# Expert stage: rows, gates and sums turned by VectorE in 32x32 blocks and put together through memory

**Trace summary.** How to read it: one execution, slowest core, us unless ns; L and a number is a source line. 1 busy time by engine, 2 the same in 40 slices (tenths; PEclk the granted TensorE clock), 3 DMA queues, 4 the chain that set the end, 5 groups by cost and what they waited for, 6 DMA issues and landing times. The chain is left out here.

```text
span 1231.6 us, 28610 instructions
## 1 busy us (share of the span) xinstructions
PE 1207.8 (98%) x9923; PEld 989.1 (80%) x9923; DVE 1071.3 (87%) x2075; ACT 919.5 (75%) x1598; POOL 746.1 (61%) x828
## 2 busy tenths in 40 slices
PE   8999999999999999999999999999999999999997
PEld 6787887777888888888888888888888878799976
DVE  7999998997798898987988988988879887889996
ACT  5899998887777777777777777777777776777762
POOL 5677777855476565654654755656646523477773
PEclk9999999999999999999999999999999999999999
DMA  6411111108867777677687677677776776111004
GB/s 155 102 36 30 34 30 32 37 14 196 187 172 176 178 182 175 168 182 176 167 193 177 172 184 176 179 175 174 182 176 165 188 187 177 39 31 31 23 2 137
DMA packets 126414, 160.05 MB, mean 130 GB/s; under 512 B 21016, under 2 KB 59744, under 8 KB 126304
## 3 DMA queue, kind: packets, MB, share of 16 engines
q1 hardware_dynamic: 121472, 156.36, 51.3%
q10 hardware_dynamic: 4832, 2.30, 0.7%
HBM read 152.31 MB, written 6.29 MB: 129 GB/s over the span
## 5 line engine op out<-in xcount | busy, mean ns | idle before, releaser
L1084 POOL TENSOR_TENSOR e_ml<-e_m,e_mh 128x1024 fp32r<-128x1024 f32 x80 | 191.9, 2406 | 146.6 <-ACT e_mh L1241 146.6
L1241 ACT CAST e_mh<-e_m 128x1024 fp32r<-128x1024 f32 x256 | 267.5, 1045 | 6.5 <-DVE e_m L1164 6.5
L1231 ACT ACTIVATE shared<-shared 128x1024 f32<-128x1024 f32 x171 | 173.0, 1012 | 132.2 <-PE shared L1269 130.9
L1173 DVE TENSOR_TENSOR e_ml<-e_m,e_mh 128x1024 fp32r<-128x1024 f32 x176 | 241.9, 1374 | 25.8 <-ACT e_mh L1241 25.8
L1164 DVE TENSOR_TENSOR e_m<-shared,raw 128x1024 f32<-128x1024 f32 x171 | 207.2, 1212 | 54.0 <-ACT shared L1231 54.0
L1284 PE MATMUL e_py<-e_mh,wdl 128*128 128x512 f32 x512 | 202.9, 396 | 0.0
L1283 PE MATMUL e_py<-e_mh,wdh 128*128 128x512 f32 x512 | 202.6, 396 | 0.0
L1287 PE MATMUL e_py<-e_ml,wdh 128*128 128x512 f32 x512 | 160.9, 395 | 0.1
L1267 PE MATMUL shared<-r_xh,wuh 128*128 128x512 f32 x349 | 141.4, 405 | 0.1
L1269 PE MATMUL shared<-r_xl,wuh 128*128 128x512 f32 x349 | 137.9, 395 | 0.0
L1268 PE MATMUL shared<-r_xh,wul 128*128 128x512 f32 x349 | 137.9, 395 | 0.0
(11 more groups left out here) (256 smaller groups left out, 2817.5 us busy)
## 6 DMA issues: line engine op xcount, KB each, us to landing
raw<-gates_scratch SPq DMA_DIRECT2D x512, 256.0 KB, 4.2
x_res<-in_x_dram SPq DMA_DIRECT2D x64, 64.0 KB, 1.8
xcT<-in_ctxT_dram SPq DMA_DIRECT2D x64, 64.0 KB, 1.9
held<-in_ctx_dram SPq DMA_DIRECT2D x32, 128.0 KB, 2.1
raw<-in_L_ffn_W_up_dram SPq DMA_DIRECT2D x4, 512.0 KB, 5.0
raw<-in_L_ffn_W_down_dram SPq DMA_DIRECT2D x4, 512.0 KB, 5.8
gates_scratch<-raw SPq DMA_DIRECT2D x16, 128.0 KB, 2.3
out_dram<-t_res SPq DMA_DIRECT2D x8, 256.0 KB, 2.9
```

Of the source, the lines that this page charges most:

```text
L1084: nc.gpsimd.tensor_tensor(flat(ml[k][:]), flat(m[k][:]), flat(mh[k][:]).bitcast(F32), ALU.subtract).then_inc(m_low[1], 1)
L1173: nc.vector.tensor_tensor(flat(ml[k][:]), flat(m[k][:]), flat(mh[k][:]).bitcast(F32), ALU.subtract).then_inc(m_low[0], 1)
L1231: nc.scalar.activation(flat(pu[k]), flat(pu[k]), ACT.Silu).then_inc(silued, 1)
L1241: nc.scalar.copy(flat(mh[k][:]), flat(m[k][:])).then_inc(m_high, 1)
```

**Starting point.**

| what | value |
| --- | --- |
| time, median of 3 runs | 1233.09 us (1231.79 to 1233.2) |
| the profiled execution: its time, its span | 1233.57 us, 1231.6 us |
| busy PE, PEld, DVE, ACT, POOL | 1207.8, 989.1, 1071.3, 919.5, 746.1 us |
| mean granted TensorE clock | 0.999 of full speed |
| DMA, mean over the span | 130 GB/s |

**Computes.**

```python
x = x + xattn0(layernorm(x), ctx)
x = x + _L0_ffn_ref(layernorm(x), ...)   # this stage
x = x + xattn1(layernorm(x), ctx)        # needs the new x, and its row statistics
x = x + ffn1(layernorm(x))

def _L0_ffn_ref(x, centroids, expert_biases, Ws_up, Ws_down, W_up, W_down):  # E=64, F=64, TOP_K=8
    shared = silu(xf @ Ws_up) @ Ws_down
    aff = xf @ centroids.T
    _, idx = top_k(aff + expert_biases, TOP_K)
    w = sigmoid(take_along_axis(aff, idx, axis=1))
    w = w / (sum(w, axis=-1, keepdims=True) + 1e-08)
    cw = zeros((T, E)).at[arange(T)[:, None], idx].add(w)
    h = silu(einsum('td,edf->etf', xf, W_up))
    y = einsum('etf,efd->etd', h, W_down)
    return shared + einsum('etd,te->td', y, cw)
```

**Patch.** VectorE's transpose turns each 32x32 block by itself, so a whole turn needs the blocks to be moved as well; a store to memory and a load put them in place. Rows: VectorE turns the normalised chunk, ScalarE's queue stores it in four pieces and loads it as one. Sums: VectorE turns `py` straight out of PSUM in place of ScalarE's copy, ScalarE's queue stores and loads. Gates: VectorE turns them, and their store, which was there before as one DMA from SyncE's queue, becomes two. The copies of the turned rows and of the turned gates on ScalarE go away. The normalisation on GpSimd moves from turn 12 to turn 1, its statistics on VectorE from turns 11 and 12 to 0 and 1, the addition of the sums from turn 5 to 8. In turn 2 the `down` products go ahead of the `up` products. The first chunk starts its routing three turns later, and its rows are stored and loaded by SyncE's queue.

```diff
+        self.gT = self.gate.rearrange("p j e -> p (j e)")
+        self.cwF = self.y_rows[0:E]
...
-    def turn_in(self, pe, pt, c):
-        at_least(pe, self.norms.normed, c + 1)
-        at_least(pe, self.g_out, c)
-        for j in range(4):
-            ins = self.nc.tensor.transpose(pt[:, j, :], self.norms.xn[:, j, :], self.cst["ident"][:])
-        ins.then_inc(self.turned, 1)
+    def turn_rows(self, dve, c):
+
+        at_least(dve, self.norms.normed, c + 1)
+        self.nc.vector.transpose(self.x_turned.rearrange("p (b j i) -> p b j i", b=4, j=4),
+                                 self.norms.xn.rearrange("p j (b i) -> p b j i", b=4)).then_inc(self.rows_turned, 1)
+
+    def store_rows(self, sp, c, blocks=range(4)):
+
+        at_least(sp, self.rows_turned, c)
+        at_least(sp, self.x_loaded, 16 * (c - 1))
+        for b in blocks:
+            place = self.x_scratch[32 * b:32 * b + 32].rearrange("i (a r) -> a i r", a=4)
+            sp.dma_start(place, self.x_turned[:, b * P:(b + 1) * P]).then_inc(self.x_stored, 16)
+
+    def load_rows(self, sp, c):
+
+        at_least(sp, self.x_stored, 64 * c)
+        at_least(sp, self.affine, c)
+        at_least(sp, self.turned_out, c)
+        at_least(sp, self.x_low, c)
+        sp.dma_start(self.xs.rearrange("p a r -> p (a r)"), self.x_scratch).then_inc(self.x_loaded, 16)
+
+    def store_sums(self, sp, yT, y_out, c, blocks):
+
+        at_least(sp, y_out, c + 1)
+        at_least(sp, self.y_loaded, 16 * c)
+        for a in blocks:
+            place = self.y_scratch[32 * a:32 * a + 32].rearrange("k (b r) -> b k r", b=4)
+            sp.dma_start(place, yT[:, a * P:(a + 1) * P]).then_inc(self.y_stored, 16)
+
+    def load_sums(self, sp, y_added, c):
+
+        at_least(sp, self.y_stored, 64 * (c + 1))
+        at_least(sp, y_added, c)
+        sp.dma_start(self.y_rows, self.y_scratch).then_inc(self.y_loaded, 16)
...
-    def turned_copy(self, act, pt, c):
-        at_least(act, self.turned, c + 1)
-        self.nc.scalar.copy(self.xs, pt[:])
-
-    def high_part(self, act, pt, b):
-        self.nc.scalar.copy(self.xh[:, b, :], pt[:].rearrange("p j t -> p (j t)")).then_inc(self.turned_out, 1)
+    def high_part(self, act, c, b):
+        at_least(act, self.x_loaded, 16 * c)
+        self.nc.scalar.copy(self.xh[:, b, :].rearrange("p (j a k) -> p j a k", j=4, a=4),
+                            self.xs.rearrange("p a (j k) -> p j a k", j=4)).then_inc(self.turned_out, 1)
...
         at_least(pe, self.turned_out, c + 1)
+        at_least(pe, self.aff_out, c)
         for j in range(4):
...
     def invert(self, dve, c, tile):
         wait_apart(dve, self.summed, c + 1, self.idle["dve"])
+        at_least(dve, self.stored, 32 * c - 16 if c > 1 else 0)
         ins = self.nc.vector.reciprocal(self.gate[:, tile, :], self.den[:, tile, :])
         if tile == 3:
...
+    def turn_gates_in_blocks(self, dve, c):
+
+        at_least(dve, self.gates, c + 1)
+        self.nc.vector.transpose(self.gT.rearrange("p (b a i) -> p b a i", b=2, a=4),
+                                 self.cw.rearrange("p a (b i) -> p b a i", b=2)).then_inc(self.g_out, 1)
...
+    def store_first(self, sp):
+        sp.wait_ge(self.g_out, 1)
+        sp.dma_start(self.scratch[0], self.cwF).then_inc(self.stored, 16)
+
     def store(self, sp, c, b):
-        wait_apart(sp, self.g_out, c + 1, self.idle["sp"])
-        sp.dma_start(self.scratch[b], self.cwF.rearrange("e j t -> e (j t)")).then_inc(self.stored, 16)
+        at_least(sp, self.g_out, c + 1)
+        for half in range(2):
+            place = self.scratch[b, 32 * half:32 * half + 32].rearrange("i (j r) -> j i r", j=4)
+            sp.dma_start(place, self.gT[:, half * P:(half + 1) * P]).then_inc(self.stored, 16)
...
-        pt = psum("e_pt", [P, 4, P])
-        pt_aff = pt[:, 0:2, :].rearrange("p a (b e) -> p (a b) e", e=E)
+        pt_aff = psum("e_pt", [P, 4, E])[:]
...
                 def norm(c):
-                    routing.await_turned(pool, c - 1)
+                    after(routing.x_stored, 64 * (c - 1))
...
+                    if i == 1 and exists(c + 2):
+                        norm(c + 2)
+                    if exists(c + 1):
...
-                    if i == 9 and not first:
+                    if i == 12 and not first:
                         y_root(c - 1)
-                    if i == 12 and exists(c + 2):
-                        norm(c + 2)
...
+                    if n == 0:
+                        routing.store_rows(sp, 1)
+                        routing.load_rows(sp, 1)
...
+                def y_turn(c):
+
+                    at_least(dve, down_done, (c + 1) * GROUPS)
+                    at_least(dve, routing.y_stored, 64 * c)
+                    nc.vector.transpose(yT.rearrange("p (a j i) -> p j a i", a=4, j=4),
+                                        py[:].rearrange("p (j a k) -> p j a k", j=4, a=4)).then_inc(y_out, 1)
+
                 def y_add(c):
-                    at_least(dve, y_turned, c + 1)
-                    nc.vector.tensor_tensor(x_res[:, bass.ds(c * 4, 4), :], x_res[:, bass.ds(c * 4, 4), :], pt[:],
+                    at_least(dve, routing.y_loaded, 16 * (c + 1))
+                    tiles = x_res[:, 4 * c:4 * c + 4, :].rearrange("p j (b i) -> p j b i", b=4)
+                    nc.vector.tensor_tensor(tiles, tiles, routing.y_rows.rearrange("p (b j i) -> p j b i", b=4, j=4),
                                             ALU.add).then_inc(y_added, 1)
...
+                    if n == 0:
+                        routing.turn_rows(dve, 1)
+                    if live(n, 0, turns) and i == 2 and n >= GROUPS:
+                        y_turn(chunk(0) - 1)
...
+                    late = 3 if first else 0
+                    if exists(c + 2):
+                        if i == 0:
+                            stats_of(c + 2)
+                        if i == 1:
+                            aggregate(c + 2)
                     if exists(c + 1):
...
+                        if i == (FULL - 1 if first else 12):
+                            routing.turn_gates_in_blocks(dve, c + 1)
                     if not first:
-                        if i == 5:
+                        if i == 8:
                             y_add(c - 1)
-                        if i == 7:
+                        if i == 9:
                             y_stats_of(c - 1)
-                        if i == 8:
+                        if i == 11:
                             y_aggregate(c - 1)
-                    if exists(c + 2):
-                        if i == 11:
-                            stats_of(c + 2)
-                        if i == 12:
-                            aggregate(c + 2)
+                    if i == 5 and exists(c + 2):
+                        routing.turn_rows(dve, c + 2)
...
-                        if i == 2 and not first:
-                            y_copy(c - 1)
...
+                    if live(n, 0, turns):
+                        if i in (4, 5) and c > 0:
+                            routing.store_sums(act, yT, y_out, c - 1, (2 * i - 8, 2 * i - 7))
+                        if i == 7 and c > 0:
+                            routing.load_sums(act, y_added, c - 1)
+                        if 8 <= i < 12 and exists(c + 2):
+                            routing.store_rows(act, c + 2, (i - 8,))
+                        if i == 14 and exists(c + 2):
+                            routing.load_rows(act, c + 2)
                     if not live(n, 0, turns) or not exists(c + 1):
                         return
-                    if i == (1 if first else 0):
-                        routing.turned_copy(act, pt, c + 1)
-                        routing.high_part(act, pt, (r // GROUPS + 1) % 3)
-                    if i == 2:
+                    if i == (3 if first else 0):
+                        routing.high_part(act, c + 1, (r // GROUPS + 1) % 3)
+                    if i == (4 if first else 2):
                         routing.affinities_out(act, pt_aff, c + 1)
-                    if i == 13:
-                        routing.gates_copy(act, pt, c + 1)
...
-                def turn_out(c):
-                    at_least(pe, y_out, c + 1)
-                    for j in range(4):
-                        ins = nc.tensor.transpose(pt[:, j, :], yT[:, j * P:(j + 1) * P], cst["ident"][:])
-                    ins.then_inc(y_turned, 1)
...
-                        if not (isinstance(n, int) and n < UPS_AHEAD):
+                        if not (isinstance(n, int) and n < UPS_AHEAD) and i != 2:
                             up(n, i, r % 3, (r // GROUPS) % 3)
                     if live(n, RING, turns):
                         down(n - RING, (r - RING) % GROUPS, r % 3, chunk(RING))
+                    if live(n, 0, turns) and i == 2:
+                        up(n, i, r % 3, (r // GROUPS) % 3)
                     if not live(n, 0, turns):
                         return
                     c = chunk(0)
```

(93 more changed lines are left out.)

**Forecast.** TensorE was taken to bound the expert stage; removing its transposes was counted as 25 us saved, less 2 to 3 us allowed for VectorE's fuller turns, giving 1210 us, range 1203 to 1231.

**Outcome.** The edit cost 1.3% of the run time.

The changed kernel takes 1249.66 us (1245.68 to 1252.19, 4 runs) against 1233.08 us: a ratio of 1.0134, interval 1.0106 to 1.0162. It is 1.3% slower, where 1210 us was forecast. The profiled execution took 1245.68 us, the lowest of the four, with a span of 1243.9 us.

What follows compares the result with a forecast made beforehand.

Steps and rivals of the forecast that it cites:

- TensorE bounds the stage, and what leaves it shortens the stage: Expert stage: TensorE's products fill all 48.2 us of a chunk; removing three sets of transposes was counted as 25 us saved.
- About 2 us of new work a chunk on VectorE: Three added VectorE operations over 128x512, priced from a 0.68 us addition; VectorE then has 44 of a 46.5 us chunk.
- The bounces sit some turns ahead of their readers, so they should mostly be hidden: Stores and loads through memory, set against 2.3 us for the store of gates and 4.1 us for a 256 KB load.
- ScalarE's idle time carries ten DMA issues: ScalarE loses three copies' work and gains ten DMA issues a chunk; its 13 us of idle time were to carry that.
- The load of the sums as the tightest place: Among the bounces, the load of the sums, issued one turn ahead of VectorE's addition, was called the tightest.
- Its own way to about 1245 us: Slower case: 1.4 us block transposes and 2 to 3 us waits for sums make VectorE bound at about 49 us a chunk.

**Why the prediction was wrong.**

The forecast was 1210 us, 1203 to 1231; the kernel takes 1249.66 us, against 1233.08 us before. The main cause is the way through memory: the block turns need a store and a load of rows and of sums (a bounce), and ScalarE, VectorE and TensorE wait for the landings in order. With the bounces of rows and sums left out, and all of VectorE's turns kept, the changed kernel took 1238.2 us, 11.4 us less. In a kernel in which the first chunk was turned by TensorE, the last chunk's load of sums came later and the statistics came earlier, leaving the bounces out took the time from 1240.9 to 1224.8 us, the only version faster than the kernel before; in the profiled executions the 14 chunks after the first fell from 672.2 to 663.8 us. The second cause is the schedule that makes room for the bounces: with the first chunk turned by TensorE as before, and its routing no longer three turns late, the changed kernel took 1243.2 us, 6.4 us less. Even the best version lies 14.8 us above the forecast; the transposes alone were priced 9.3 us too high, as the next paragraph shows.

**TensorE bounds the stage, and what leaves it shortens the stage: right, but the size was not.** The prediction put the three sets of transposes at 0.6 us each, 27 us in all, cut to 25. They are worth about 1.05 us a chunk, some 15.7 us over 15 chunks: TensorE's busy time in a middle chunk falls from 48.2 to 47.2 us. The timeline of the kernel before showed it, around one set (start, us, engine, line):

```profile
657.79 0.60 PE L946 MATMUL e_pt<-ident,raw 128*64 128x128 f32 x4
658.14 0.48 PE L1267 MATMUL shared<-r_xh,wuh 128*128 128x512 f32 x1
```

The set is busy for 0.60 us, but the next product starts 0.35 us after the set does: the busy times of these products overlap. The other two kinds of set stand 0.36 and 0.35 us ahead of their next product, and three of 0.35 us make the 1.05. The Trainium skill ("Trainium Kernel Development and Optimization", Performance Expectations) says that the busy time of matrix products is a bad metric for how close a kernel is to the roofline, because they are pipelined. These two rows show the same overlap, 0.60 us busy for 0.35 us of the stream.

**About 2 us of new work a chunk on VectorE: right for the turns, too low for the engine.** The block turns took 1.8 us a chunk; the turn of the gates covers 128x256 values, where the prediction counted three of 128x512. VectorE's busy time in a middle chunk rose by 3.0 us, from 42.1 to 45.1, as an operation of 0.17 us now takes 2.1 us beside GpSimd (last section). It was not what made the kernel slower: with the turns cut to 32 columns the changed kernel took 1250.1 us, the same, and the 1224.8 us were reached with all of VectorE's work in place. With the other delays taken out the same cut gave 1236.3 against 1240.9 us, with intervals that overlap.

**"The bounces sit some turns ahead of their readers, so they should mostly be hidden": this step failed.** The prediction set landing times of 2.3 and 4.1 us, from transfers that had the DMA engines busy at a share of 0.69, against turns of 2.8 us. With the bounces added the share is 0.85 in a middle chunk, and the spreads of the gates (256 KB each, from SyncE's queue) land in 5.5 us; in the version without bounces that took 1224.8 us they land in 4.5 us at a share of 0.76. In the last chunk the stores of the sums had not landed some 12 us after their issue, with the engines at a share of 1.06 or more; that VectorE, with 36.2 us of work there and not 45.1, called for the spreads faster is likely, but no run shows it alone. Leaving the bounces out saved 11.4 us, and 16.1 us in the better schedule. The Trainium skill ("DMA: Bandwidth & Descriptors", Issuing engines are not separate DMA queues) says that DMAs of ScalarE's and of SyncE's queues run on the same 16 engines and interleave. The trace agrees: spreads from SyncE's queue take 5.5 us with bounces on ScalarE's queue and 4.5 us without.

**ScalarE's idle time carries ten DMA issues: the issues fit, the order does not.** A store takes some 0.53 us to issue and a load 0.33 us, about 5 us of the 13 us free. But a load that waits for a store's landing holds up the silu behind it on ScalarE: 6.0 us in the last chunk. With that one load four turns later, and the addition behind it, the kernel took 1245.5 us, 4.1 us less.

**The load of the sums as the tightest place: right place, wrong price.** The prediction named this load as the one with the least slack and gave it nothing in its sum. Its own way to about 1245 us, near the time measured, needed block turns of 1.4 us, which took 0.69, and a wait of VectorE for the sums of 2 to 3 us in every chunk. In the changed kernel VectorE waited for them three times, 5.1 us in all; that the number comes close is luck. With the first chunk, the last load and the statistics changed, one middle chunk shows what a late load does: VectorE waits 3.1 us for it and the chunk takes 51.6 us, where 47.45 us is the rule without bounces.

**The moves in the schedule were left out of the sum.** The normalisation ahead of the routing on GpSimd, and the first chunk's routing three turns late, stood in the diff. The first chunk grew from 51.4 to 60.0 us, and stayed at 60.2 us with no bounces of rows and sums in it; turned by TensorE, with its routing on time but the normalisation still first, it took 52.8 us, so the late routing is most of it. In the middle chunks the low part of the split operand, which GpSimd forms, came 0.6 us late for TensorE, more than half of the 1.05 us gained. When statistics taken three turns earlier removed that wait, the time did not fall (1252.6 us): with the bounces in place VectorE waited 17.4 us for loaded sums, where it had waited 5.1.

What stays open is how the 11.4 and the 16.1 us of the bounces divide between slower spreads, ScalarE's issues and its order, and VectorE's waits for loads: leaving the bounces out takes all of these away at once. In the profiled executions of the changed kernel, with bounces and without, only 7.7 us lie between the spans, 4.8 of them in the last chunk; the profiled executions of the versions with bounces were mostly the fastest of their kernels, and where the slower ones lose more was not seen.

**What to carry to other kernels.**

Price work removed from a pipelined engine by the distance between the starts of its neighbours (0.35 us here), not by its busy time (0.60 us). A transfer put in place of compute brings a landing time that grew here with the load of the DMA engines (spreads of 256 KB: 4.1, 4.5 and 5.5 us at shares of 0.69, 0.76 and 0.85), and a wait in the order of the engine whose queue issues it. So put no work that others need behind a wait for a landing, and leave more slack where the DMA engines are full. When a change moves other work to make room for itself, sum the moves as well, above all in the first chunk, where nothing is ahead.

**What was not expected of the hardware.**

A VectorE operation on 128x4 values takes 0.17 us in the kernel before and 2.1 us in 14 of the 15 chunks of the changed kernel, in which it starts some 0.3 us after a GpSimd operation on two operands in SBUF. VectorE's line and GpSimd's in the timeline of the changed kernel:

```profile
712.85 2.09 DVE L972 TENSOR_SCALAR raw<-raw 128x4 f32<-128x4 f32 x1
```

```profile
712.52 2.39 POOL L1133 TENSOR_TENSOR e_ml<-e_m,e_mh 128x1024 fp32r<-128x1024 f32 x1 [4.74 <-ACT e_mh L1313]
```

It ends at 714.94 us, just after GpSimd's operation at 714.91. In the one chunk in which no GpSimd operation runs beside it, it takes 0.17 us in the changed kernel too. In 14 chunks of the kernel before it takes 0.17 us and starts 0.03 to 0.05 us ahead of the same GpSimd operation, as here:

```profile
652.99 0.17 DVE L932 TENSOR_SCALAR raw<-raw 128x4 f32<-128x4 f32 x1
```

```profile
653.03 2.40 POOL L1084 TENSOR_TENSOR e_ml<-e_m,e_mh 128x1024 fp32r<-128x1024 f32 x1 [1.43 <-ACT e_mh L1241]
```

The addition of the sums took 0.68 us with one operand in PSUM, and 1.24 us on average with both in SBUF. Here too it is the neighbour and not the place of the operand alone: in 11 of the 15 chunks the addition starts while a GpSimd operation has some 0.6 to 0.7 us to run, and takes 1.1 to 1.3 us; in the last chunk, with 2.2 us left to run, it takes 2.8 us; where it starts first it takes 0.69 us (at 754.50 us, with GpSimd at 754.60). The Trainium skill ("SBUF — State Buffer", SBUF: two separate sides) says that the two engines share a pair of SBUF ports, which the instruction that starts first holds until it ends, while the other is blocked; for VectorE it names operations with two SBUF inputs, and those in a mode that uses two ports. These rows fit that. And one store issue by ScalarE took 0.53 us of its queue (1024.01 to 1024.54 us), while a silu of the same engine ran (1023.58 to 1024.59 us).
